# Attention and mixture-of-experts layer: zero matmuls in the prologue, two low parts moved to GpSimd, later statistics moved back

## What was changed

Four things change, all before the fifth turn of the loop. GpSimd fills a tile `keep` with zeros, and TensorE multiplies it by itself into the bank `ps_turn`, whose result nobody reads: 14 times at the start, 12 times behind the first transposes, and 3 to 8 times ahead of some projections and row-maximum products (the `AWAKE` tables; the number stands for matmuls of 512 columns). The low parts of the value and output weights are formed by GpSimd, behind its eight copies and ahead of its loop, instead of by VectorE in turn -1; their readers wait for the new semaphore `vo_lo`. The statistics of tiles 4 to 31 are taken in three portions instead of four, at (-3, 2), (-2, 0) and (-1, 0). The variance that follows them, with GpSimd's power behind it, moves from (-2, 1) to (-1, 1).

```diff
--- before.py
+++ after.py
@@ -143,6 +143,7 @@
         rmax = take(2 * QT * 2).rearrange("p (r t h) -> p r t h", r=2, t=QT)
         negmax = f16(take(QT * P // 2)).rearrange("p (t c) -> p t c", t=QT)
         rden = take(2 * QT).rearrange("p (r t) -> p r t", r=2)
+        keep = f16(ctxn.rearrange("p r t c -> p (r t c)")[:, 0:S // 2])
         w_raw = take(2 * 3 * P).rearrange("p (r k n) -> p r k n", r=2, k=3)

         raw_q, raw_k = (take(H * K, num_at + i * H * K) for i in range(2))
@@ -218,6 +219,7 @@
         dve_step = sem("dve_step")
         act_step = sem("act_step")
         bv_spread = sem("bv_spread")
+        vo_lo = sem("vo_lo")
         a_norm = sem("a_norm")
         a_shift = sem("a_shift")
         pool_const = sem("pool_const")
@@ -237,6 +239,7 @@
         max_scores = sem("max_scores")
         max_done = sem("max_done")
         negmax_zero = sem("negmax_zero")
+        keep_ready = sem("keep_ready")
         negmax_done = sem("negmax_done")
         maxrow_ps = sem("maxrow_ps")
         maxrow = sem("maxrow")
@@ -500,6 +503,7 @@
         @block.gpsimd
         def _(pool):

+            pool.memset(keep, 0.0).then_inc(keep_ready, 1)
             pool.memset(ident, 0.0).then_inc(pool_const, 1)
             pool.wait_ge(pool_const, 1)
             pool.affine_select(out=ident, in_=ident, compare_op=ALU.not_equal, fill=1.0, base=0,
@@ -522,6 +526,9 @@
             pool.wait_ge(in_rest, 6 * 16)
             for n in range(HP):
                 pool.tensor_copy(bv_rows[:, n, :], bv_c[:, n:n + 1].broadcast_to([P, P])).then_inc(bv_spread, 1)
+            for k, (lo_, hi_, raw) in enumerate(((wv_lo, wv_hi, raw_v), (wo_lo, wo_hi, raw_o))):
+                pool.wait_ge(act_step, ACT_VO - 1 + k)
+                pool.tensor_tensor(lo_, raw.rearrange("p (n c) -> p n c", n=HP), hi_, ALU.subtract).then_inc(vo_lo, 1)

             def constants():

@@ -726,6 +733,7 @@
                     if s == 0:
                         if isinstance(p, int) and p == 1:
                             act.wait_ge(dve_step, A_DONE)
+                            act.wait_ge(vo_lo, 2)
                         exponential(0)
                         if valid(t):
                             hi(0, batch_of(u, batch, 3)[0])
@@ -881,14 +889,8 @@
                 if (p, s) in STATS_AT:
                     dve.wait_ge(in_x, 16)
                     statistics(*STATS_AT[p, s])
-                if (p, s) == (-2, 1):
+                if (p, s) == (-1, 1):
                     variance(QT, NT, A_VAR1)
-                if (p, s) == (-1, 2):
-                    dve.wait_ge(act_step, ACT_VO)
-                    weights_lo(wv_lo, wv_hi, raw_v)
-                    assert n_step[0] == V_READY, n_step[0]
-                if (p, s) == (-1, 3):
-                    weights_lo(wo_lo, wo_hi, raw_o)
                 if (p, s) == (0, 2):
                     dve.wait_ge(act_step, ACT_REST)
                     step_no_wait(nc.vector.tensor_tensor(router_lo, ps8[3][:, 0:E], router_hi, ALU.subtract))
@@ -1208,9 +1210,16 @@
                     transposes(TURN_AT[p, s])


+            def keep_awake(n):
+                for _ in range(n):
+                    mm(ps_turn, keep[:, 0:P], keep, True, True)
+
+            pe.wait_ge(keep_ready, 1)
+            keep_awake(AWAKE_FIRST)
             pe.wait_ge(pool_const, 2)
             pe.wait_ge(dve_step, XN_READY)
             transposes(0)
+            keep_awake(AWAKE_TURN)
             pe.wait_ge(dve_step, Q_READY)
             pe.wait_ge(tr_a_lo, 1)

@@ -1271,6 +1280,7 @@
                         half = (p + 2) // 2 if isinstance(p, int) else batch * (HP // 2) + (u + 2) // 2
                         pe.wait_ge(stacked[up % 2], 80 * (half + 1))
                     for q in (q0, q0 + 1):
+                        keep_awake(AWAKE_MAXIMA.get((pair, q), 0))
                         if pair == 0:
                             wait(pe, max_done, q - 2)
                         elif q == q0:
@@ -1313,6 +1323,7 @@

                     if not valid(t):
                         return
+                    keep_awake(AWAKE_PROJECT.get((p, which), 0))
                     n, _ = batch_of(u, batch, 3)
                     wh, wl = ((wq_hi, wq_lo), (wk_hi, wk_lo))[which]
                     if which == 0:
@@ -1386,7 +1397,7 @@
                         if valid(p):
                             n, _ = batch_of(u, batch, 0)
                             if p == 0:
-                                pe.wait_ge(dve_step, V_READY)
+                                pe.wait_ge(vo_lo, 1)
                             pe.wait_ge(qk_lo, upto(2 * t + 2, 2 * PAIRS))
                             for k in range(QT):
                                 last = product(ps_proj[:, k * P:(k + 1) * P], *tokens(p, k * P, P),
@@ -1399,6 +1410,8 @@
                             wait(pe, y_added, p - 4 + 1)
                             if p == PAIRS - 1:
                                 pe.wait_ge(coef_sb, 1)
+                            if p == 3:
+                                pe.wait_ge(vo_lo, 2)
                             pe.wait_ge(turned[(u + 1) % 2], 32 * ((p - 3) // 2 + 1))
                             pe.wait_ge(maxrow, upto(p + 1 + 1, PAIRS))
                             for k in range(QT):
@@ -1467,16 +1480,20 @@
 Q_READY = XN_READY + 2
 QK_READY = XN_READY + 3
 A_VAR1 = QK_READY + NT - QT + 7
-V_READY = A_VAR1 + 1
-ROUTER_READY = A_VAR1 + 3
-A_DONE = A_VAR1 + 4
+ROUTER_READY = A_VAR1 + 1
+A_DONE = A_VAR1 + 2
 ACT_QK = 1 + 8 + 2
 ACT_VO = ACT_QK + 2
 ACT_REST = ACT_QK + 3

-STATS_AT = {(-3, 2): (QT, 14), (-3, 3): (14, 20), (-2, 0): (20, 26), (-2, 1): (26, NT)}
+AWAKE_FIRST, AWAKE_TURN = 14, 12
+AWAKE_PROJECT = {(-2, 0): 8, (-2, 1): 8, (-1, 1): 8}
+AWAKE_MAXIMA = {(0, 2): 4, (0, 3): 3, (1, 0): 6}
+
+
+STATS_AT = {(-3, 2): (QT, 14), (-2, 0): (14, 22), (-1, 0): (22, NT)}
 TURN_AT = {(n + n // 2 + 1, 0): n for n in range(1, B)}
 NORM_AT = {(n + n // 2, 3): (n, range(QT)) for n in range(1, B)}

```

## The computation

```python
h = layernorm(x)
q, k, v = (einsum('bsd,dhk->bshk', h, W) + b for W, b in ((Wq, bq), (Wk, bk), (Wv, bv)))
attn = softmax(einsum('bqhk,bshk->bhqs', q, k) / sqrt(64))
a = einsum('bqhk,hkd->bqd', einsum('bhqs,bshk->bqhk', attn, v), Wo) + bo
y = h + a
x = x + layernorm(y, eps=1e-3) * gamma + beta
f = layernorm(x)
scores = sigmoid(f @ router_w.T)          # 8 of 64 experts, out of 4 of 8 groups
x = x + experts(f, scores) + shared_expert(f)
```

## Baseline

| | |
|---|---|
| time, median of 3 (lowest, highest) | 1254.53 us (1254.5, 1254.82) |
| span of the profiled execution | 1253.1 us |
| busy: PE, DVE, ACT, POOL | 97%, 85%, 71%, 79% |

### Profiler output for the unedited kernel

One profiled execution on the slowest core, in us unless ns is written; L12 is line 12 of the kernel. 1 busy time (PEld: TensorE's weight loads), 2 busy tenths in 40 slices (PEclk: granted clock), 3 DMA queues, 4 the chain that ended last, 5 costly groups with the idle time before them and its releaser, 6 DMA issues. The chain is left out here.

```text
span 1253.1 us, 33481 instructions
## 1 busy us (share of the span) xinstructions
PE 1220.3 (97%) x12473; PEld 684.5 (55%) x12473; DVE 1065.1 (85%) x1967; ACT 885.5 (71%) x1586; POOL 992.1 (79%) x1218
## 2 busy tenths in 40 slices
PE   3999999999999999999999999999999999999998
PEld 0466666666666666666666644444444444444443
DVE  6789888888888998989999788787888878787875
ACT  4788877777777778787777666666667676667554
POOL 2788888888888999988888586868786877777665
PEclk7899999999999999999999999999999999999999
DMA  7455565665654655654565254444444444444442
GB/s 185 103 105 110 99 116 106 111 110 113 107 113 107 123 109 116 109 115 109 110 114 109 69 145 127 142 140 140 139 144 134 142 136 141 137 131 136 139 143 85
DMA packets 186863, 152.60 MB, mean 122 GB/s; under 512 B 104721, under 2 KB 143953, under 8 KB 186705
## 3 DMA queue, kind: packets, MB, share of 16 engines
q1 hardware_dynamic: 186704, 150.50, 50.6%
HBM read 80.16 MB, written 3.15 MB: 66 GB/s over the span
## 5 line engine op out<-in xcount | busy, mean ns | idle before, releaser
L1179 PE MATMUL bank<-arena 128*128 128x65 f16 (+2 forms) x12344 | 1210.0, 263 | 19.8 <-DVE arena L1059 7.1
L1179 PEld LDWEIGHTS bank<-arena 128*128 128x128 f16 (+1 forms) x12344 | 669.7, 98 | 547.5 <-issue 88.2
L570 POOL TENSOR_TENSOR arena<-arena 128x512 f16<-128x512 f32 x504 | 538.1, 1094 | 81.7 <-ACT arena L723 81.4
L608 POOL TENSOR_TENSOR arena<-arena 128x256 f16<-128x256 f32 x528 | 342.4, 676 | 131.8 <-ACT arena L784 126.8
L723 ACT ACTIVATE arena<-bank 128x512 f32<-128x512 f32 x512 | 291.7, 595 | 120.8 <-PE bank L1179 104.0
L1050 DVE TENSOR_REDUCE arena<-bank 128x2 f32<-128x1024 f32 x256 | 311.5, 1218 | 43.3 <-PE bank L1179 43.2
L784 ACT ACTIVATE arena<-arena 128x512 f16<-128x512 f32 x264 | 164.7, 624 | 96.8 <-DVE arena L1144 95.2
L1144 DVE TENSOR_TENSOR arena<-arena,bank 128x512 f32<-128x512 f32 x264 | 181.6, 688 | 59.1 <-ACT bank L779 36.2
L1136 DVE TENSOR_TENSOR arena<-arena,bank 128x512 f32<-128x512 f32 x256 | 173.8, 679 | 26.8 <-PE bank L1179 24.1
L779 ACT ACTIVATE bank<-bank 128x512 f32<-128x512 f32 x264 | 153.3, 581 | 56.7 <-PE bank L1179 56.2
L1059 DVE SCALAR_TENSOR_TENSOR arena<-bank,arena 128x512 f16<-128x512 f32 x128 | 95.3, 744 | 18.9 <-ACT arena L713 18.7
(11 more groups left out here) (106 smaller groups left out, 369.2 us busy)
## 6 DMA issues: line engine op xcount, KB each, us to landing
arena<-coef_rows SPq DMA_DIRECT2D x512, 128.0 KB, 2.9
arena<-arena SPq DMA_DIRECT2D x256, 128.0 KB, 2.4
arena<-arena SPq DMA_DIRECT2D x64, 256.0 KB, 3.1
arena<-in_L_attn_x SPq DMA_DIRECT2D x9, 256.0 KB, 3.5
arena<-in_L_ffn_Wg SPq DMA_DIRECT2D x32, 64.0 KB, 2.3
arena<-in_L_ffn_Wu SPq DMA_DIRECT2D x32, 64.0 KB, 2.2
arena<-in_L_ffn_Wd SPq DMA_DIRECT2D x32, 64.0 KB, 2.2
arena<-arena SPq DMA_TRANSPOSE x128, 3.4
```

Of the source, the lines that this page charges most:

```text
L570: last = pool.tensor_tensor(num_lo[:, u % 2, s, h, :], num[:, u % 2, s, h, :], num_hi[:, u % 2, s, h, :, 1], ALU.subtract)
L608: last = pool.tensor_tensor(hid_lo[:, r, at], hid[:, r, at], hid_hi[:, r, at], ALU.subtract)
L1179: return nc.tensor.matmul(out_, lhsT, rhs, start=start, stop=stop, skip_group_check=True)
```

## Forecast, written ahead of the run

TensorE is hardly idle from about 45 us, so prologue gains or losses stay in the end time. 1254.5 plus 2.3 (wait for GpSimd) plus 1.2 (lower clock) gave 1258.0 us, range 1254.0 to 1260.5.

## On the chip

About level: a run takes 0.15% more time than it did.

The changed kernel took 1256.45 us, the median of 20 runs (1254.99 to 1258.63); the kernel before took 1254.63 us in 20 runs beside them (1253.92 to 1255.84). The ratio is 1.0015, 95% interval 1.0008 to 1.0021: slower by 1.8 us, 0.15%. The runs of the changed kernel spread over 3.6 us, those of before over 1.9 us. The profiled execution spans 1254.6 us, 1.5 us more than the one of before.

The account below looks back on a forecast made before the run.

Parts of the forecast that it names:

- The path: Prologue: GpSimd's lengthened serial chain makes TensorE wait 2.3 us longer at the first context, spending the lead there.
- the lead: Prologue: faster clock for first projections and emptier VectorE bring the first heads' scores about 2 us sooner.
- the clock term: First context: several idle microseconds in TensorE's wait may lower the clock again, costing another 1.2 us.
- The chain's length: GpSimd, power through low parts of the first numerators: back to back, ending at 52.7 us instead of 49.14.
- The wait behind it: First context: TensorE reads the last low part at about 50.4 us, so it waits 2.3 us longer.
- The place of the variance: GpSimd's prologue: the variance, now behind a later low part, takes 1.2 us and ends near 30.7 us.
- its way to a faster kernel: Prologue: GpSimd's chain ends in time, TensorE's 3 us stay, 1251.5 us; faster by over 0.2% got 0.14.

## Looking back

### Why the prediction was right in direction and had two terms too large

**The main cause.** The change made the kernel 1.8 us slower (1256.45 against 1254.63 us) because GpSimd got two subtractions of 1024 columns, 4.20 us, ahead of the low parts of the first pair's numerators, which TensorE needs for its first context. Those ended at 51.50 us instead of 49.14, and TensorE stood still for 1.21 us in front of them, in a program that has hardly any idle time behind that point. With the two subtractions alone given back to VectorE the wait was gone and the kernel took 1254.6 us, against 1254.7 us before the change; with one of them done twice on GpSimd it took 1260.87 us. TensorE's later work follows GpSimd almost one for one: the low parts ended at 51.50 us in the changed kernel, at 50.94 with ten more matmuls on zeros and at 50.91 with the statistics put back, and a fixed step of VectorE behind the contexts came at 58.94, 58.36 and 58.34 us. The subtractions need not carry the whole loss: with the statistics and the variance put back in their old places, and the subtractions left on GpSimd, the kernel took 1255.13 us against 1254.84 us before, no clear loss. How the 1.8 us divide between the two is not shown.

**The path was named rightly.** The prediction held that GpSimd's serial chain (power, copies, two subtractions, weight split, low parts) would make TensorE wait at the first context, that this wait would swallow what the emptier VectorE and the faster first projections gave, and that the shift would stay to the end. The trace shows the chain without a gap, the wait, and a shift that is 1.29 us at 59 us and 1.5 us at the end. What it does not show is the lead being spent in the wait: it was lost before (see the clock term).

**The chain's length was 1.2 us too long.** The prediction let it end at 52.7 us; it ended at 51.50. The term at fault is the eight copies: they were put in at 3.60 us as in the trace before, and took 1.94. Before, two of them were long, as GpSimd's timeline in narrow windows shows, while VectorE ran two subtractions of 1024 columns one behind the other, from 34.78 to 37.22 us:

```profile
35.20 0.95 POOL L524 COPY arena<-arena 128x128 f32<-128x128 f32 x1 [6.91 <-DMA arena<-in_L_ffn_router_w]
```

```profile
36.09 1.29 POOL L524 COPY arena<-arena 128x128 f32<-128x128 f32 x1
```

The median copy takes 0.29 us; the two that met VectorE's subtractions took 0.95 and 1.29. In the changed kernel, with those subtractions off VectorE, all eight copies took 0.29 us each. With the subtractions back on VectorE the copies took 2.62 us. The Trainium skill, SBUF, section "Who interferes with whom", states that a VectorE instruction with two SBUF inputs contends with a GpSimd instruction that reads SBUF, and that the later of the two is blocked until the other is done. The rows above agree: each long copy ends within 0.2 us of the end of one of the two VectorE instructions (36.0 and 37.2 us). The other terms came within 0.5 us: the variance ended at 31.15 us (30.7 predicted), the subtractions took 4.20 us (4.1), eight low parts 8.02 (8.1).

**The wait behind it was 1.2 us and not 2.3.** That is the same miss carried on: TensorE came to the last low part at about 50.4 us, the time that the prediction took from the trace before, and GpSimd had it 1.2 us sooner than forecast. That the time fits is luck in part: with the predicted lead of about 2 us TensorE would have come sooner and waited longer. The end would have been the same, as GpSimd sets it. So the loss was 1.8 us where 3.5 were predicted, and 0.15% where more than 0.2% was held likeliest.

**The clock term, 1.2 us, did not come where it was put.** In the changed kernel's trace the clock stays at 1.00 through the wait of 1.21 us. It fell earlier, from 43.0 to 46.4 us, behind TensorE's idle 2.2 us before 40.7 us, and there the lead of 1.6 us went. No row of the prediction gives the 1.2 us. Its reason is not wrong for longer waits: where GpSimd had one more subtraction TensorE waited 4.8 us and the clock was down from 52.4 to 59.3 us, and the kernel lost 4.4 us for 2.1 us of added work; without the zeros a wait of 3.3 us was followed by 0.50 from 53 to 56 us.

**The place of the variance.** The prediction made the later variance a link of the chain, with GpSimd's copies starting at 35.5 us; they started at 35.98 us, as the variance ended at 31.15 and not at 30.7 us. Before the change, with the variance early, they had started at 35.20 us, because they waited for the small weights to land. So the later variance explains at most 0.8 us of GpSimd's delay in these profiles, and the profiles that have the later variance differ by as much among themselves (copies from 35.37 to 36.27 us).

**Where the gain went.** The zeros did raise the clock for the first projections: keys and queries of pair 0 were ready at 15.2 us instead of 16.1. The lead that the prediction put at about 2 us, and at 3 us in its way to a faster kernel, was 1.6 us at 40.7 us. It was lost between 43 and 48 us at half clock, and what was left of any lead would have ended in the wait for GpSimd. Ten more matmuls on zeros that held the clock there gave 1255.8 us, no clear gain, with TensorE waiting 1.5 us for GpSimd instead. The remaining parts of the change together, without the moved subtractions, are worth nothing that could be measured (1254.6 against 1254.7 us).

**Open.** The zeros alone on the kernel before were not tried. What part the later statistics have in the loss is not shown. The clock fell at different times in the profiles (34.4, 34.8, 35.4, 36.5, 39.2 and 43.0 us), which would fit the wider spread of the changed kernel's runs; that link is argued, not shown.

### What to carry to other kernels

Before work moves to an engine with a low busy share, follow that engine's own program from the last thing it waits for to the first thing that the bottleneck reads from it: here GpSimd was idle for many microseconds of the prologue and still had only 1.3 us of slack where it mattered (its low parts ended at 49.14 us, and TensorE wanted the last at about 50.4). A duration taken from the trace before may hold only while its neighbours stay; an instruction whose longest run is four times its median, like the copies here (1.29 against 0.29 us), may be held by something that the change removes. Filler matmuls can cost: ten of them, run while the clock was at 0.50, stood in front of the row maxima, which came 2.1 us later (44.16 against 42.03 us).

### What the runs showed of the hardware

In these traces the granted clock reads 1.00 until its first change, whatever the matmuls do. In the changed kernel the first fourteen matmuls on zeros, and the twelve behind the first transposes, are

```profile
1.32 5.21 PE L1181 MATMUL bank<-arena 128*128 128x512 f16 x14 [1.32 <-POOL arena L506]
```

```profile
8.60 2.75 PE L1181 MATMUL bank<-arena 128*128 128x512 f16 x12
```

The first start 0.43 us apart, as at 1.2 GHz; the second take 0.23 us each, near 2.4 GHz (512 columns in 0.21 us). The column reads 1.00 for both, and for the kernel before too, whose first projections at 11.89 us took four matmuls in 1.87 us. Without any zeros it reads 1.00 up to 52.7 us, while three matmuls of 512 columns at 28.33 us take 1.46 us. So in these traces the spacing of matmuls tells the clock early in the program, and the column does not; the first slice of PEclk in the pages is to be read with that in mind. The Trainium skill, TensorE: Matmul & The Clock Gate, section "What's actually happening", says that the throttled state is the default and that activity releases it; the spacings agree.
